# Last batch of a decoder layer: weight loads moved behind most spreads of places, a separate order table, and the last normalisation on ScalarE

**Trace summary.** One profiled execution on the slowest core, in us unless ns is written; L12 is line 12 of the kernel. 1 busy time (PEld: TensorE's weight loads), 2 busy tenths in 40 slices (PEclk: granted clock), 3 DMA queues, 4 the chain that ended last, 5 costly groups with the idle time before them and its releaser, 6 DMA issues.

```text
span 1408.6 us, 23518 instructions
## 1 busy us (share of the span) xinstructions
PE 1140.1 (81%) x8471; PEld 954.4 (68%) x8478; DVE 950.7 (67%) x2060; ACT 734.0 (52%) x961; POOL 395.2 (28%) x307
## 2 busy tenths in 40 slices
PE   5787889899799789879878979975342999999991
PEld 3676777677587677767667767643222899999991
DVE  5665865886987778789788787534142666666654
ACT  1323276676766856758666676565540333333330
POOL 4403203323512511711431351121121022222223
PEclk9899899999999999999999999986555999999996
DMA  8000173273363445237326235435812044444424
GB/s 340 31 1 1 29 171 78 58 160 82 94 144 69 109 108 121 72 93 161 83 51 155 68 95 123 109 88 143 253 28 73 5 110 110 110 108 109 110 28 134
DMA packets 46098, 141.35 MB, mean 100 GB/s; under 512 B 8893, under 2 KB 26278, under 8 KB 33449
## 3 DMA queue, kind: packets, MB, share of 16 engines
q1 hardware_dynamic: 36536, 122.26, 33.9%
q0 software_dynamic: 9456, 17.71, 5.8%
HBM read 117.26 MB, written 22.87 MB: 99 GB/s over the span
## 4 chain that ended last, share of the span: by engine, by line
PE 53%; DVE 21%; issue 9%; ACT 7%; DMA 6%; POOL 3%; SPq 1%; DVEq 0%; POOLq 0%; ACTq 0%
PE bank L607 48%; PE bank L610 4%; DMA nhat<-places 4%; DVE acc L1366 4%; DVE actx L1591 2%; DVE Ta L1379 1%; ACT nhat L1177 1%; DVE y L1325 1%; POOL XT L1856 1%; ACT nhat L1183 1%; DVE Tb L1379 1%; DMA msw<-in_msw 1%; DVE o L1471 1%; ACT gs L1060 1%; POOL XT L1859 1%
## 5 line engine op out<-in xcount | busy, mean ns | idle before, releaser
L1366 DVE SCALAR_TENSOR_TENSOR acc<-vpad,msw,acc 128x256 f32<-128x256 f32 x472 | 211.6, 510 | 3.5
L1177 ACT ACTIVATE nhat<-nhat,minus_place 120x2048 f32<-120x2048 f32 x80 | 159.8, 1997 | 27.3 <-DMA nhat<-places 27.3
L1183 ACT ACTIVATE nhat<-nhat 120x2048 f32<-120x2048 f32 x80 | 152.9, 1911 | 1.1
L1935 POOL DMA_INDIRECT y_rows<-ye,yrow_i x48 | 77.3, 1611 | 224.9 <-DVE ye L1740 216.8
L607 PE MATMUL bank<-w_part,hT_part 128*128 128x256 f32 x1152 | 140.1, 283 | 0.0
L607 PE MATMUL bank<-xeT_part,w_part 128*128 128x512 f32 (+1 forms) x768 | 137.8, 341 | 1.5 <-DVE xeT_part L1690 1.5
L607 PEld LDWEIGHTS bank<-w_part,hT_part 128*128 128x128 f32 x1152 | 138.7, 192 | 0.0
L607 PEld LDWEIGHTS bank<-xeT_part,w_part 128*128 128x128 f32 x768 | 120.1, 192 | 18.7 <-issue 1.9
L1060 ACT ACTIVATE W<-bank 128x512 f32<-128x512 f32 x144 | 83.6, 597 | 78.7 <-PE bank L607 72.6
L607 PE MATMUL bank<-nhat,tab 120*32 120x256 f32 x1280 | 94.4, 418 | 35.9 <-ACT gs L1060 30.5
L1885 POOL TENSOR_TENSOR prod<-gs,Qs 128x512 f32<-128x512 f32 x40 | 53.1, 1327 | 242.0 <-ACT gs L1060 241.6
(11 more groups left out here) (265 smaller groups left out, 2528.7 us busy)
## 6 DMA issues: line engine op xcount, KB each, us to landing
nhat<-places SPq DMA_DIRECT2D x80, 960.0 KB, 6.9
w<-in_w SPq DMA_DIRECT2D x16, 1024.0 KB, 10.0
expert_in<-gs POOLq DMA_DIRECT2D x6, 1056.0 KB, 13.0
xe<-expert_in SPq DMA_DIRECT2D x8, 792.0 KB, 6.1
xT<-in_xT SPq DMA_DIRECT2D x8, 256.0 KB, 2.9
o<-in_xT SPq DMA_DIRECT2D x8, 256.0 KB, 2.8
x_tok<-in_x_tok SPq DMA_DIRECT2D x8, 256.0 KB, 2.7
y_rows<-x SPq DMA_DIRECT2D x8, 256.0 KB, 2.7
```

Source lines behind the costliest of these rows:

```text
L1177: act.activation(nhat[b][:, :, :], nhat[b][:, :, :], ACT.Abs, bias=away[0:S2, 0:1]).then_inc(sem["near"], 1)
L1183: act.activation(nhat[NEAR[n]][:, :, :], nhat[NEAR[n]][:, :, :], ACT.Relu, scale=-1.0, bias=1.0).then_inc(sem["nhat"], 1)
L1366: ins = dve.scalar_tensor_tensor(dst, src, w, dst, ALU.mult, ALU.add)
L1935: pool.indirect_dma_start(out=y_dram, out_offset=bass.IndirectOffsetOnAxis(ap=yrow_i[j][:, t:t + 1], axis=0), in_=ye[j][:, t, :], in_offse ...
```

**Timings so far.**

- median of 3 runs: 1401.82 us
- profiled execution: 1410.42 us, span 1408.6 us, mean granted clock 0.914
- busy: PE, DVE, ACT, POOL: 1140.1, 950.7, 734.0, 395.2 us
- x1 of batch 7 written: from 945.36 us
- places of batch 7 stored: from 960.37 us
- Abs of spread n = 4, 7, 9 begins on ACT: 995.48, 1017.65, 1031.07 us
- 970 to 1000 us: DMA share 0.93, 239 GB/s, PE clock 0.67
- 1000 to 1030 us: DMA share 0.72, 201 GB/s, PE clock 0.50
- first matmul of the experts: 1093.12 us
- last normalisation: first moments, last row: 1387.38, 1403.20 us
- POOL reciprocal root, 128x2; a plain operation, 128x16: 729 ns, 262 ns

**Reference program.**

```python
# x: 8 x 256 x 256; ctx: 8 x 120 x 256
x = layernorm(x + delta_rule_attention(x))      # short convolutions, chunked delta rule, gate, Wo
x = layernorm(x + sampled_cross_attention(ctx, ctx, x))
x = layernorm(x + mixture_of_experts(x))        # 8 experts, top 2, D=256, hidden=1024

def sampled_cross_attention(k, v, q):           # 16 heads of 16, NK=5 sampled places per head
    K, V, Qp = k @ Wk.T + bk, v @ Wv.T + bv, q @ Wq.T + bq
    off = Qp @ Woff.T + boff                     # a place for each token, head and sample
    ix = place(off)                              # modulo the valid length, then scaled
    sk, sv = interpolate(K, ix), interpolate(V, ix)
    attn = softmax(Qp / sqrt(HD) . sk)           # over the 5 samples
    return (attn . sv) @ Wo.T + bo
```

**Patch.** The weights of expert 0 are issued between the spreads n = 8 and n = 9, those of expert 1 behind n = 9. B of batch 7 and R of batch 6 run in the order of a table of their own, DRAIN, on all engines. In it `x1T`, `Qc` and `off` of B stand before `gather1` of R (they stood behind `gather0` and `gather1`), and `norm`, `pos` and some other segments of R stand later among those of B. The last normalisation is made by ScalarE as `Identity(scale * x + bias)`, with the scale 1/sigma and the bias -mean/sigma, and the bias is made by two further operations of GpSimd for each batch; they were two operations of DVE for each batch, which stood between the moments of the batches.

```diff
@@ -91,7 +91,7 @@
     w1_parts=2, w2_hi=1, w2_parts=1, x_hi=3, h_parts=16, w_in0=32, w_in1=32, be_in0=32,
     be_in1=32, xe_in0=16, xe_in1=16, meta=7, ye=6, y_add=16 * NT,
 
-    fvar=4, frs=1, fo=2,
+    fvar=4, frs=3, fo=2,
 )
 for j in range(3):
     PER[f"near_in{j}"] = 16 * NEAR.count(j)
@@ -125,17 +125,23 @@
 ).split()
 
 
-def order(names):
+DRAIN = (
+    "R B B B R R R R R B B B R R B B R B B R B R B B R R B B B B B B R B B B B R B B B B B "
+    "B B B"
+).split()
+
+
+def order(names, table=ORDER):
 
     ahead = {name: iter(SEGMENTS[name]) for name in names}
-    return [(name, next(ahead[name])) for name in ORDER if name in names]
-
-
-def run(**stages):
+    return [(name, next(ahead[name])) for name in table if name in names]
+
+
+def run(table=ORDER, **stages):
 
 
     ahead = {name: next(stages[name]) for name in stages}
-    for name, segment in order(list(stages)):
+    for name, segment in order(list(stages), table):
         if name in stages and ahead[name] == segment:
             ahead[name] = next(stages[name], None)
     assert all(ahead[name] is None for name in stages), ahead
@@ -421,6 +427,7 @@
         fmv = [keep(f"fmv{j}", [P, NC, 2]) for j in range(B)]
         fve = [keep(f"fve{j}", [P, NC]) for j in range(B)]
         frs = [keep(f"frs{j}", [P, NC]) for j in range(B)]
+        fshift = [keep(f"fshift{j}", [P, NC]) for j in range(B)]
         fo = [keep(f"fo{j}", [P, NC, D]) for j in range(B)]
 
         eye = mk[:, M_EYE, :]
@@ -574,10 +581,10 @@
             spread(B - 1, range(4))
             stores(B - 2)
             sp.wait_ge(sem["x1"], B * PER["x1"])
+            spread(B - 1, range(4, 9))
             load_weights(0, 0)
-            spread(B - 1, range(4, 7))
+            spread(B - 1, range(9, 10))
             load_weights(1, 1)
-            spread(B - 1, range(7, 10))
             stores(B - 1)
 
             sp.wait_ge(sem["scatter"], B * PER["scatter"])
@@ -1038,7 +1045,7 @@
                 run(A2=stage_a2(i + 1), B=stage_b(i), R=stage_r(i - 1), F=stage_f(i + 2),
                     L=stage_l(i + 1), A1=stage_a1(i + 2))
             run(A2=stage_a2(B - 1), B=stage_b(B - 2), R=stage_r(B - 3), L=stage_l(B - 1))
-            run(B=stage_b(B - 1), R=stage_r(B - 2))
+            run(DRAIN, B=stage_b(B - 1), R=stage_r(B - 2))
             run(R=stage_r(B - 1))
             for ring in (F, L, R, A, Bk, G):
                 for b in range(len(ring["banks"])):
@@ -1280,6 +1287,12 @@
                     stage_c(pair * 2 + j, pair, j)
             stage_c(E - 2, E // 2 - 1, 0)
             stage_c(E - 1, E // 2 - 1, 1, more=False)
+            for i in range(B):
+                act.wait_ge(sem["frs"], total("frs", i, PER["frs"]))
+                for c in range(NC):
+                    nc.scalar.activation(fo[i][:, c, :], fx[i][:, c, :], ACT.Identity,
+                                         bias=fshift[i][:, c:c + 1], scale=frs[i][:, c:c + 1])\
+                        .then_inc(sem["fo"], 1)
 
 
         @block.vector
@@ -1747,11 +1760,6 @@
                 dve.wait_ge(sem[f"f_in{i}"], 16)
                 moments(fx[i], fbn[i], fmv[i], fve[i], "fvar")
                 end(("fvar",))
-
-            def finish(i):
-                begin(i, ("fo",))
-                normalize(i, fx[i], fo[i], fmv[i], frs[i], "frs", "fo")
-                end(("fo",))
 
             dve.wait_ge(first_in, FIRST)
             dve.wait_ge(zeroed, 2)
@@ -1802,9 +1810,6 @@
             stage_c(E - 1, E // 2 - 1, 1, more=False)
             for i in range(B):
                 add_norm(i)
-                if i:
-                    finish(i - 1)
-            finish(B - 1)
 
 
         @block.gpsimd
@@ -1940,7 +1945,12 @@
 
             def norm_d(i):
                 pool.wait_ge(sem["fvar"], total("fvar", i, 4))
+                pool.tensor_scalar(fshift[i][:, :], fmv[i][:, :, 0], -1.0, None, ALU.mult)\
+                    .then_inc(sem["frs"], 1)
                 rsqrt(frs[i][:, :], fve[i][:, :], [2], "frs")
+                pool.wait_ge(sem["frs"], total("frs", i, 2))
+                pool.tensor_tensor(fshift[i][:, :], fshift[i][:, :], frs[i][:, :], ALU.mult)\
+                    .then_inc(sem["frs"], 1)
 
             for n, (ap, value) in enumerate(
                     ((pre[:, :, 0:3], 0.0), (vpad[:, :, 0:PAD], 0.0),
```

**Effect.** The kernel now needs 0.83% less time.

The changed kernel takes 1392.46 us, the median of 19 runs (1386.41 to 1398.82), beside 1403.36 us for the kernel before in 19 runs (1394.66 to 1411.15). The ratio is 0.9917, with a 95% interval of 0.9900 to 0.9934. By the ratio that is 11.6 us less, where 14 us were forecast. Ratios here are estimated from the fast runs of both kernels and are not the quotient of the two medians, which differ by 10.9 us.

The account below looks back on a forecast made before the run. The prediction took the chain of waits over batch 7's spreads, around its cross attention, as the bound. Its terms, 11 - 2 + 2 + 3 = 14 us saved from 1401.8 us, gave 1388 us, range 1379 to 1398 us.

Parts of the forecast that it names:

- What the weights cost ahead of a spread: Batch 7's cross attention: two spreads queue behind two weight transfers each; moving these gives back 4.5 and 6.4 us, 11 together.
- three waits of the chain: Batch 7's cross attention: waits on spreads of 11.04, 12.93 and 6.58 us, the third with no weights ahead.
- What the last spread pays: Last spread, now behind expert 0's weights: most should have moved some 8 us after their issue; 2 us charged.
- The order table: Last cross attention: x1's transposes start without the gather ahead, batch 7 waits less often behind batch 6; 2 us saved.
- The forecast delay of batch 6's rest: Last cross attention: the order table delays batch 6's rest, and its x2 store ahead of spread 4, by 1 to 2 us.
- The last normalisation: End of the kernel: DVE loses 4.4 and 1.54 us of operations, a batch passes every 1.3 us; 3 us saved.
- The feared way to slower: Last spread queues 6 us, x2's store holds spread 4 by 4, batch 6's delay costs 3, GpSimd's operations 2: 1406 us.

**Why the prediction was right, and which terms were off.**

The forecast was 1388 us, 14 us less; measured were 1392.46 us and 11.6 us less (ratio 0.9917, 0.9900 to 0.9934). Direction, main mechanism and range held; the sum was 2.4 us too large, and in two of its steps the queue was misread. The gain of 0.8% lies within 1%, to which the forecast gave 0.46. Gains in us are worked out from the ratio, which is not the quotient of the two medians. Below, a spread is one of the ten transfers (0 to 9) of the last batch's places to 120 partitions, Abs 4, 7 and 9 are ScalarE's first operations on the spreads 4, 7 and 9, x1 is the moment when the last batch's x1 is written, the store is that of the places to DRAM, and the table is the order table of the last cross attention.

**The main cause.** The gain comes from the queue of the spreads: two 1024 KB transfers of weights no longer stand ahead of spread 4, and two more no longer ahead of spread 7. With this order of the queue as the only edit the kernel took 1395.89 us beside 1406.40 us, a ratio of 0.9941 (0.9909 to 0.9972), 8.3 us less, and the stretch from the store of the places to the experts' first transposes fell from 128.45 to 121.01 us. With the order table as the only edit the ratio was 0.9997 (0.9968 to 1.0026) and that stretch 129.08 us.

**What the weights cost ahead of a spread (forecast 4.5 and 6.4 us, 11 together).** The forecast took three waits of the chain: two long ones, each with two weight transfers issued just before it, and a third that shows a spread alone. In both long ones "just before" was misread. The first wait, 11.04 us, was on spread 5: expert 0's weights had been issued 6.6 us before it, and spread 4 stood in between. It was spread 4 that stood right behind them, and it took 11.95 us from its issue to Abs 4. Expert 1's weights were not issued just before spread 7 but 10.6 us or more ahead of it (from 993.47 us, beside 1004.70 us). They delayed it all the same, because spreads 4, 5 and 6 stood ahead of them: the DMA engines moved 224 GB/s, the rate of spreads, until 1004 us, and 367 GB/s from 1004 to 1009 us.

The sum of 11 us was a little too large. With the weights moved alone, the stretch to Abs 4 fell by 4.8 us, and from Abs 4 to Abs 7 by 5.2 us, 10.0 us together. The waits themselves fell nearly as forecast: spread 5's from 11.04 to 6.64 us, 4.4 us, and spread 7's from 12.93 to 7.04 us, 5.9 us. But the earlier arrival uncovers smaller waits on other spreads, on spread 6 for one, 0.66 us where there was none. In the changed kernel's own trace spread 7 waited 9.07 us. In kernels that differ from it by the edit named alone it waited 6.66 us with expert 1's weights held back, 6.98 us with both experts' weights held back (and the splits of expert 0's weights later), and 7.05 us with the old order table; why it took 9.07 us in that one trace stays open.

**What the last spread pays (forecast 2 us).** That it would queue behind expert 0's weights was right, and the size a little small: Abs 7 to Abs 9 grew by 2.4 us with the weights moved alone, and by 3.3 us in the changed kernel. With expert 1's weights held back the last spread still waited 8.96 us, and with both experts' weights held back 6.61 us, the cost of a spread alone. So expert 0's weights ahead of it are the main cause. With expert 1's weights held back, the DMA engines still moved some 400 GB/s, the weights' rate, until 3 us after the last spread's issue, and only then the 210 GB/s of a spread. In the changed kernel that rate ended about 1 us after the issue, but was back 3 us before the spread had landed, so there part of the 9.84 us may come from expert 1's weights behind it.

That the size came out near has luck in it. The forecast put the last spread's issue some 8 us behind that of the weights; it was 12.0 us with expert 1's weights held back and 14.3 us in the changed kernel. It also left out that spreads 7 and 8 stand ahead of the weights: with expert 1's weights held back, these took the engines for 9 us after the weights' issue, at 220 GB/s. The two errors go against each other.

The Trainium skill, *DMA: Bandwidth & Descriptors*, section *Queues, rings and completion order*, says that each DMA engine consumes the descriptors of one queue's ring in order. The trace with expert 1's weights held back agrees: the weights' rate of 400 GB/s comes first, to 1003 us, and the last spread's rate of about 210 GB/s behind it.

**The order table (forecast 2 us).** From x1 to the store of the places it gives 1.8 us where the clock was mostly at 1.2 GHz on both sides (14.28 to 12.47 us, granted clock 0.60 and 0.57). 0.8 us of it are x1's transposes, which no longer stand behind a gather, as forecast; 1.0 us, which the forecast didn't have, is a DVE operation that no longer runs beside a GpSimd multiplication. The net value isn't settled: 0.9997 with the table alone, and 0.9939 (0.9915 to 0.9962) for the whole change without it beside 0.9917 (0.9900 to 0.9934) with it, estimates that put it between nothing and some 3 us and whose intervals overlap. The forecast delay of batch 6's rest by 1 to 2 us is in the traces. The store of batch 6's x2, behind which spread 4 stands, is issued 23.4 us after the store of the places with the table alone and 22.7 us in the changed kernel, beside 21.4 us before and 21.7 us without the table. So the 1.8 us had gone by Abs 4 with the table alone (49.6 us from x1, beside 49.4 us before), and 1.5 us of them were left with the weights moved too (43.0 us, beside 44.6 us without the table).

**The last normalisation (forecast 3 us).** From the last expert's output to the end of the span it took 31.45 us before and 28.26 us after, 3.2 us less, and 28.55 us with this part alone; the forecast held. GpSimd's further operations took 0.22 and 0.20 us beside 0.72 us for the root, and DVE's moments set the pace, 1.34 us for a batch.

**The sum.** By the traces of the parts it is 7.4 us for the weights and 3 us for the normalisation, and with the table's 0 to 3 us, 10.4 to 13.4 us, which holds the 11.6 us measured. Put the forecast's way: 11 - 2 for the weights should have been 10 - 2.4, and the table's 2 us can't be confirmed. The feared way to slower, with 6 us of queueing for the last spread and small operations of 0.7 us on GpSimd, did not come about.

**What to carry to other kernels.**

A bulk load that nobody needs yet costs about its whole transfer time (4.4 and 5.9 us here for 2 MB, which moved at some 400 GB/s) when it is issued ahead of a small load that somebody waits for on the same queue. Put it behind the last load of the chain, or early enough ahead of one that it has moved by then. What counts for that is not the time between the two issues but what stands ahead of both in the queue: a pair of transfers issued 12 us before the awaited load still cost 2.4 us here, and a pair issued 10.6 us before cost some 5.9 us, since spreads stood ahead of them. Two transfers issued 0.4 us behind the last awaited one added between nothing and 0.9 us, by single traces. When two orders of work are compared by one trace each, compare stretches between anchors, and look at the granted clock of each stretch first.

**What the runs showed of the hardware.**

- The stretch from x1 of the last batch to the store of its places, the same instructions in the same order, took 14.28 us at a granted clock of 0.60 and 10.20 us at 1.00. The eight matmuls that make Qc took 3.75 us in the first and 1.97 us in the second.
- GpSimd's indirect DMA took 0.97 us alone and 1.94 and 1.89 us beside a DVE subtraction of two 128x2048 tiles; each of the two ended 0.84 to 0.85 us after the DVE operation next to it had ended, and their starts lay 2.24 us apart instead of 1.27 us. The Trainium skill, *SBUF — State Buffer*, section *SBUF: two separate sides*, describes an exclusive lock on a port pair that DVE and GpSimd share, which the loser waits out. The two ends in this trace agree with that. So does, with the roles changed, the DVE operation of 1.33 us beside a GpSimd multiplication, which took 0.35 us without it: it ended 0.14 us after the multiplication had.
- The spreads, one DRAM row of 8 KB for each of 120 partitions, moved at 205 to 225 GB/s with the DMA engines over 0.9 busy, and the weights at about 400 GB/s at the same share. A spread of 960 KB takes the engines as long as nearly 2 MB of weights.
- ScalarE's `Identity` with scale and bias per partition takes 1.09 us for two tiles of 128x256 where DVE took 0.73 us, and is still the better place, since DVE was what set the pace.
